# Per-sample fp32 Gram matrices in the column tiles of the TensorE array, in place of 128 x 128 products of split operands

## The chip, the cores and the metric

The kernel runs on one core of one Trainium2 chip. The metric is the device time of one execution in microseconds (us), the median over several runs.

## The reference

The program is a recommendation tower: 26 embedding lookups per sample, the dot products of all pairs of the 27 vectors (26 embeddings and the dense vector), and three dense layers.

```python
# B = 2048 samples, D = 128, 26 tables (rows 1000 to 125000), all fp32
e = stack([tbl_f[ids[:, f]] for f in range(26)], axis=1)          # B x 26 x 128
combined = concatenate([e, r_dense_x[:, None, :]], axis=1)        # B x 27 x 128
interact = einsum('bfd,bgd->bfg', combined, combined)             # B x 27 x 27
z = interact[:, triu_i, triu_j]                                   # B x 351
h = concatenate([z, r_dense_x], axis=1)                           # B x 479
h = maximum(h @ W_top1 + b_top1, 0)                               # 512
h = maximum(h @ W_top2 + b_top2, 0)                               # 256
y = h @ W_top3                                                    # B x 1
```

## The kernel before, in words

A batch is 256 samples, two tiles (t = 0, 1) of 128; there are 8 batches (`ITERS`). The first, the second and the last are written out, batches 2 to 6 run in a hardware loop (its branch is line 491). The order of work within a batch is a list written out by hand (`FIRST`, `ORDER`, `LAST`); TensorE (PE), ScalarE (ACT) and VectorE (DVE) walk the same list, and each does its own part of every entry, in order. The layers of a batch run within the next batch's list.

- **Gathers** (L353, POOL). 18 of the 26 features are fetched by indirect DMA, one instruction per feature and tile, 36 a batch, 288 in all, into `emb[t]`. There is one buffer for each t: the gathers for tile t of a batch wait until the transposes of that tile of the batch before are done (`s_group`).
- **`turn`** (L398). PE transposes the gathered features, four at a time (the fifth group has two), into one of two PSUM banks `group_ps`; ACT writes the group as fp32r into the high half of `embT` (L524), DVE subtracts (L692) and writes the rest into the low half. A feature is thus held as high + low.
- **`pick`** (L387). The other 8 features come from tables of 1000 rows kept in SBUF, also as high and low parts: DVE makes a one-hot matrix (L675), PE multiplies 8 chunks of the high table and 8 of the low one with it, into the left and right half of a bank, and ACT copies both halves (128 x 512).
- **`dense`**: the dense vector, high by ACT and low by DVE (L754).
- **`gram`** (L419). For each group of four samples (a quad, 32 of them in a tile) one matmul: the stationary operand is the high part of the four samples, 4 x 32 columns; the moving one the high and low parts of the same four, 2 x 4 x 28 columns. Of the 128 x 224 result only the four diagonal blocks are used. A tile takes 8 steps of 4 quads, with two PSUM buffers; ACT (L524) and DVE (L711) copy the blocks out to `grams`, shared out by the list `GRAM_SHARES`.
- **After step 7** DVE transposes `grams[:, t]` in blocks of 32 x 32 (L719), so that samples lie on partitions. **`add`** (L733, L736): DVE writes the 351 pairs of a sample to `z`, as high x high plus high x low (7 instructions), and then adds low x high (7 more).
- **`pairs`** (L430): PE transposes `z` in 3 blocks, ACT copies it to `zT`. **`layer`** 0 to 6 (L442, L451, L459): the dense layers in fp32, with ACT's relu between. One fp32 matmul of the code appears as two weight loads and two matmuls in the trace. **`early`** 0 to 6 in `LAST` are the same layers for tile 0 of the last batch alone; those for tile 1 end the program.

Of the kernel before, what the change touches and what calls it, by code (L numbers as in the profile page):

```python
# [26 lines left out]
GSLOTS = FEATS + 1  # L27
GCOLS = 2 * GSLOTS - 2
LOW0 = GSLOTS - 1
# [5 lines left out]
STEPS = 8  # L35
# [33 lines left out]
    ("gram", 0, 1), ("onehot", 0), ("gram", 0, 2), ("gram", 0, 3), ("gram", 0, 4), ("onehot", 1), ("turn", 1, 0),  # L69
    ("turn", 1, 1), ("gram", 0, 5), ("turn", 1, 2), ("gram", 0, 6), ("turn", 1, 3), ("turn", 1, 4), ("gram", 0, 7),  # L70
    ("gram", 1, 0), ("gram", 1, 1), ("add", 0), ("gram", 1, 2), ("gram", 1, 3), ("gram", 1, 4), ("gram", 1, 5),
    ("gram", 1, 6), ("gram", 1, 7), ("pairs", 0),
]
ORDER = [
    ("onehot", 2), ("pick", 0), ("ids", 1), ("add", 1), ("pick", 1), ("turn", 0, 0), ("onehot", 3), ("pick", 2),
    ("pairs", 1), ("turn", 0, 1), ("turn", 0, 2), ("layer", 0), ("dense", 0), ("turn", 0, 3), ("onehot", 4),
    ("pick", 3), ("onehot", 5), ("turn", 0, 4), ("ids", 0), ("onehot", 6), ("layer", 1), ("onehot", 7), ("onehot", 0),
    ("pick", 4), ("pick", 5), ("pick", 6), ("pick", 7), ("turn", 1, 0), ("gram", 0, 0), ("gram", 0, 1),
    ("turn", 1, 1), ("turn", 1, 2), ("gram", 0, 2), ("gram", 0, 3), ("layer", 2), ("gram", 0, 4), ("gram", 0, 5),
    ("turn", 1, 3), ("turn", 1, 4), ("gram", 0, 6), ("gram", 0, 7), ("layer", 3), ("gram", 1, 0), ("gram", 1, 1),  # L80
    ("layer", 4), ("add", 0), ("gram", 1, 2), ("gram", 1, 3), ("layer", 5), ("onehot", 1), ("gram", 1, 4),
    ("gram", 1, 5), ("layer", 6), ("gram", 1, 6), ("gram", 1, 7), ("pairs", 0),
]
LAST = [
    ("pick", 0), ("ids", 1), ("add", 1), ("turn", 0, 0), ("pick", 1), ("pairs", 1), ("onehot", 2), ("turn", 0, 1),
    ("turn", 0, 2), ("layer", 0), ("onehot", 3), ("turn", 0, 3), ("turn", 0, 4), ("layer", 1), ("pick", 2), ("onehot", 4),
    ("pick", 3), ("dense", 0), ("onehot", 5), ("turn", 1, 0), ("layer", 2), ("pick", 4), ("onehot", 6), ("turn", 1, 1), ("pick", 5),
    ("onehot", 7), ("layer", 3), ("pick", 6), ("pick", 7), ("turn", 1, 2), ("gram", 0, 0), ("gram", 0, 1), ("layer", 4),
    ("gram", 0, 2), ("turn", 1, 3), ("gram", 0, 3), ("layer", 5), ("gram", 0, 4), ("turn", 1, 4), ("gram", 0, 5),
    ("layer", 6), ("gram", 0, 6), ("gram", 0, 7), ("gram", 1, 0), ("gram", 1, 1), ("add", 0), ("gram", 1, 2),  # L90
    ("gram", 1, 3), ("pairs", 0), ("gram", 1, 4), ("early", 0), ("gram", 1, 5), ("early", 1), ("gram", 1, 6),
    ("early", 2), ("gram", 1, 7), ("early", 3), ("early", 4), ("early", 5), ("early", 6),
]

GRAM_SHARES = [1, 2, 0, 2, 2, 2, 1, 1, 1, 2, 1, 0, 1, 2, 2, 2]
NSHARES = sum(map(bool, GRAM_SHARES))

# [4 lines left out]


def turns(order):
    return [e for e in order if e[0] == "turn"]
# [54 lines left out]
def dlrm_tower(nc, dense_x, ids, picked_ids, tables, w1_pairs, w1_dense, b1, w2, b2, w3, out):  # L160
# [6 lines left out]
    with ExitStack() as ctx:  # L167
# [3 lines left out]
        def sem(name):  # L171
# [4 lines left out]
        HIGH, LOW = 0, 1  # L176
        embT = sb("embT", [P, TPI, QUADS, 2, 4, FPAD], F32R)
# [8 lines left out]
        grams = sb("grams", [P, 2, GCOLS, FPAD])  # L186
# [10 lines left out]

        staged = [buf[0:ROWS, at:at + CHUNKS * D] for buf, size in (
            (grams.rearrange("p r x f -> p (r x f)"), 2 * GCOLS * FPAD), (zT.rearrange("p c b -> p (c b)"), KC * NB),
# [6 lines left out]
        gram_ps = [ctx.enter_context(nc.psum_tensor(f"gram_ps{k}", [P, 2, 512], F32)) for k in range(2)]  # L206
# [18 lines left out]
        s_feat_high = sem("s_feat_high")  # L225
        s_feat_low = sem("s_feat_low")
# [33 lines left out]
        def _(sp):  # L260
# [43 lines left out]
            def alongside(i, first):  # L304

                landed(i, 0)
                load_ids(i + 1, 0)
                sp.wait_ge(s_onehot, i * NP_ + HALF)  # L310
                load_pids(i + 1, 0)
                sp.wait_ge(s_feat_low, i + 1)
                load_feat(i + 1)

                landed(i, 1)
                load_ids(i + 1, 1)
                if first:
                    load_weights()
                sp.wait_ge(s_onehot, i * NP_ + NP_)
                load_pids(i + 1, 1)  # L320
                if not first:
                    sp.wait_ge(s_h1, i * 2)
# [41 lines left out]
        def _(pe):  # L364
            pe.wait_ge(s_ident, 1)

            def wait_bank(i, n, order, prev):
# [3 lines left out]
                holder = order if n >= 2 else prev  # L371
                before = banked(holder)[n - 2]
                if before[0] == "turn":
                    pe.wait_ge(s_low, i * NTURNS + (turns(holder).index(before) + 1 - (NTURNS if n < 2 else 0)))
                else:
                    pe.wait_ge(s_out, i * NGROUPS + (n - 1))

            def pick(i, order, prev, k):
# [22 lines left out]
            def gram_step(i, order, prev, t, m):  # L401

                if m == 0:

                    pe.wait_ge(s_out, i * NGROUPS + complete(banked(order), t))
                    pe.wait_ge(s_low, i * NTURNS + complete(turns(order), t))
                    pe.wait_ge(s_feat_low, i + 1)
                    if not prev and t == 0:
                        pe.wait_ge(s_pads, 1)
                n = t * STEPS + m  # L410
                if prev or n >= 2:

# [384 lines left out]
```

## Time and profile before

| | |
|---|---|
| time, median of 3 runs | 417.3 us (416.14 to 417.69) |
| profiled execution: time / span | 415.53 us / 413.7 us |
| mean granted TensorE clock | 0.955 |
| PE / PEld / DVE / ACT / POOL busy | 85% / 76% / 76% / 67% / 69% |

The span runs from the first to the last instruction of the profiled execution; the time has 1.8 us more around it. PE is the matmul part of TensorE, PEld its weight loads. In the rows a group reads: line, engine, operation, output <- input, shapes, count | busy us, mean ns of one | idle time of the engine just before, and what ended it. In a timeline a row is: start us, length us, engine, line, operation, count, and in brackets the idle time before it with what ended it.

### The profile page before, as it was taken

What the parts mean: (1) busy time and instruction counts of PE and PEld (TensorE: products, weight loads), DVE (VectorE), ACT (ScalarE), POOL (GpSimd) and SP (SyncE); (2) the same over time, 40 slices, a digit from 0 to 9 for tenths busy, and PEclk for the clock granted to TensorE, in tenths of its full rate; (3) what the DMA queues carried; (4) which work ended last, traced back from release to release, by engine and by line L of the source; (5) the groups of instructions that cost most, each with busy time, mean ns of one, the idle gap of its engine ahead of it and who ended that gap; (6) DMA issues with size and microseconds to landing.
All of it is one profiled execution on the core that took longest, in us unless ns stands there. A gap on an engine that the chain in (4) does not pass through costs nothing.

```text
span 413.7 us, 7880 instructions
## 1 busy us (share of the span) xinstructions
PE 353.4 (85%) x2340; PEld 314.1 (76%) x2340; DVE 314.8 (76%) x1027; ACT 278.2 (67%) x593; POOL 284.0 (69%) x295
## 2 busy tenths in 40 slices
PE   0657786899989999898989998989989898999686
PEld 0646675898878887897789886888789777987575
DVE  5387577977898779886998789877989699655660
ACT  2465666667885597668866788559766887458632
POOL 6777777777777777777777777777777777770000
PEclk9988956899999999999999999999999999999689
DMA  6973283233224241323223141314232231220000
GB/s 201 267 174 97 68 226 90 52 116 103 65 52 116 53 115 52 97 69 103 67 55 114 51 115 51 115 51 115 58 81 85 58 109 52 52 63 15 1 1 2
DMA packets 19511, 35.45 MB, mean 86 GB/s; under 512 B 8789, under 2 KB 11357, under 8 KB 19492
## 3 DMA queue, kind: packets, MB, share of 16 engines
q0 software_dynamic: 9216, 18.89, 17.9%
q1 hardware_dynamic: 10276, 16.32, 13.1%
q8 instruction: 10, 0.16, 0.2%
q14 instruction: 9, 0.07, 0.0%
HBM read 35.18 MB, written 0.01 MB: 85 GB/s over the span
## 4 chain that ended last, share of the span: by engine, by line
PE 53%; ACT 16%; DVE 15%; issue 9%; DMA 4%; SPq 2%; DVEq 0%; ACTq 0%
PE group_ps L387 25%; PE mlp_ps L442 11%; PE gram_ps L419 10%; ACT embT L524 8%; ACT grams L524 5%; DVE grams L711 5%; PE group_ps L398 5%; DMA w_sb<-tbl 4%; DVE onehot L675 4%; DVE z L733 3%; DVE z L736 2%; ACT pids L530 2%; SPq L291 1%; DVE grams L719 1%; PE mlp_ps L430 1%
## 5 line engine op out<-in xcount | busy, mean ns | idle before, releaser
L353 POOL DMA_INDIRECT emb<-tbl,idx x288 | 282.1, 980 | 88.3 <-issue 86.8
L524 ACT ACTIVATE embT<-group_ps 128x512 fp32r<-128x512 f32 (+1 forms) x144 | 108.7, 798 | 75.4 <-PE group_ps L387 62.6
L524 ACT ACTIVATE grams<-gram_ps 32x216 f32<-32x216 f32 x336 | 114.2, 340 | 28.6 <-PE gram_ps L419 22.4
L675 DVE TENSOR_SCALAR onehot<-pids 125x256 fp32r<-125x256 f32 x512 | 118.7, 303 | 15.2 <-PE group_ps L387 10.2
L419 PE MATMUL gram_ps<-embT 128*128 128x224 f32 x512 | 91.4, 313 | 20.5 <-DVE grams L711 8.0
L387 PE MATMUL group_ps<-onehot,table_hi 125*128 125x256 f32 x512 | 80.1, 302 | 26.7 <-DVE table_lo L682 14.2
L419 PEld LDWEIGHTS gram_ps<-embT 128*128 128x128 f32 x512 | 72.8, 207 | 39.4 <-issue 13.4
L387 PEld LDWEIGHTS group_ps<-onehot,table_hi 125*128 125x128 f32 x512 | 69.5, 201 | 31.4 <-issue 17.1
L711 DVE COPY grams<-gram_ps 32x216 f32<-32x216 f32 x176 | 67.3, 385 | 16.4 <-PE gram_ps L419 12.6
L692 DVE TENSOR_TENSOR embT<-group_ps,embT 128x512 fp32r<-128x512 f32 (+1 forms) x80 | 48.8, 633 | 38.1 <-ACT embT L524 37.7
L387 PE MATMUL group_ps<-onehot,table_lo 125*128 125x256 f32 x512 | 74.6, 291 | 0.0
L387 PEld LDWEIGHTS group_ps<-onehot,table_lo 125*128 125x128 f32 x512 | 68.9, 200 | 0.0
L442 PE MATMUL mlp_ps<-zT,w_sb 128*128 128x256 f32 (+1 forms) x288 | 63.0, 366 | 0.6 <-ACT zT L524 0.6
L442 PEld LDWEIGHTS mlp_ps<-zT,w_sb 128*128 128x128 f32 x288 | 49.6, 199 | 5.1 <-ACT zT L524 0.8
L398 PE MATMUL group_ps<-ident,emb 128*128 128x128 f32 x288 | 44.6, 284 | 6.1 <-ACT embT L524 3.5
L398 PEld LDWEIGHTS group_ps<-ident,emb 128*128 128x128 f32 x288 | 34.1, 146 | 9.7 <-issue 5.8
L719 DVE STREAM_TRANSPOSE grams<-grams 128x1728 f32<-128x1728 f32 x16 | 31.6, 1978 | 5.4 <-ACT grams L524 4.9
L451 PE MATMUL mlp_ps<-h1T,w_sb 128*128 128x256 f32 (+1 forms) x144 | 31.2, 362 | 2.0 <-ACT h1T L584 1.6
L451 PEld LDWEIGHTS mlp_ps<-h1T,w_sb 128*128 128x128 f32 x144 | 23.9, 191 | 5.6 <-ACT h1T L584 3.5
L530 ACT ACTIVATE pids<-pids,row 128x1024 f32<-128x1024 int32 x16 | 18.0, 1128 | 3.2 <-DMA pids<-picked_ids 3.2
L733 DVE TENSOR_TENSOR z<-grams 128x24 f32<-128x24 f32 (+5 forms) x112 | 19.7, 244 | 0.3
L584 ACT ACTIVATE h1T<-mlp_ps,small 128x256 f32<-128x256 f32 (+1 forms) x36 | 14.1, 445 | 6.4 <-PE mlp_ps L442 6.3
(30 smaller groups left out, 93.3 us busy)
## 6 DMA issues: line engine op xcount, KB each, us to landing
pids<-picked_ids SPq DMA_DIRECT2D x16, 512.0 KB, 3.9
emb<-tbl,idx POOLq DMA_INDIRECT x288, 2.6
grams<-tbl SPq DMA_DIRECT2D x3, 448.0 KB
w_sb<-tbl SPq DMA_DIRECT2D x3, 448.0 KB
feat<-dense_x SPq DMA_DIRECT2D x8, 128.0 KB
zT<-dense_x SPq DMA_DIRECT2D x8, 128.0 KB, 2.1
w_sb<-w_pairs SPq DMA_DIRECT2D x1, 512.0 KB
w_sb<-w SPq DMA_DIRECT2D x1, 512.0 KB
```

The source lines that it names most:

```text
L353: nc.gpsimd.indirect_dma_start(out=emb[t][:, n, :], out_offset=None, in_=tables[f], in_offset=bass.IndirectOffsetOnAxis(ap=idx[t][:, f:f + ...
L387: mm = pe.matmul(group_ps[n % 2][:, r * NB:(r + 1) * NB], part[0:ROWS, k, c, :], onehot[k % OH_BUFS][0:ROWS, c, :], start=(c == 0), stop=( ...
L398: mm = pe.transpose(group_ps[n % 2][:, k * P:(k + 1) * P], emb[t][:, f, :], ident[:])
L419: mm = pe.matmul(products.rearrange("p (s r g) -> p r s g", s=4, r=2), embT[:, t, q, HIGH].rearrange("d s f -> d (s f)"), embT[:, t, q, :, ...
L442: mm = pe.matmul(mlp_ps[:, o * NB + a:o * NB + b], w1_sb[:, c, o * P:(o + 1) * P], zT[:, c, a:b], start=(c == 0), stop=(c == KC - 1))
L451: mm = pe.matmul(mlp_ps[:, o * NB + a:o * NB + b], w2_sb[:, c, o * P:(o + 1) * P], h1T[:, c, a:b], start=(c == 0), stop=(c == O1 - 1))
L524: return nc.scalar.activation(o, x, ACT.Copy)
L675: last = nc.vector.tensor_scalar(onehot[k % OH_BUFS][0:ROWS, c, :], pidf[0:ROWS, k, :], float(c), None, ALU.is_equal)
L692: nc.vector.tensor_tensor(turned_slots(t, g, LOW), turned_group(order, t, g), turned_slots(t, g, HIGH), ALU.subtract).then_inc(s_low, 1)
L711: last = copy(gram_view(t, s, m), gram_block(n, s))
L719: nc.vector.transpose(flat, flat).then_inc(s_gramT, 1)
L733: last = nc.vector.tensor_tensor(pair, pair_view(t, -1, True, *rectangle), pair_view(t, LOW0, True, *rectangle), ALU.add)
```

## The change

All features are kept once, in fp32, in an `embT` without a high and a low half. A Gram is now four matmuls for each quad, one for each sample: 32 stationary columns (27 features and 5 zeros) and 27 moving ones, written to the 32 PSUM partitions of that sample's place in the quad, that is, to one of the four column tiles of the array. A tile takes 2 steps of 16 quads and has a PSUM buffer of its own, `gram_ps[t]`. DVE's block transpose reads these blocks from PSUM and writes `grams`; `square` copies the 351 pairs to `z` (7 instructions). `pick` accumulates the 16 chunks of high and low table in one half bank. ACT's and DVE's copies of Gram blocks, DVE's subtractions and the second set of sums go. The lists are written anew: `turn(0,4)` stands after all picks and right before `gram(0,0)`, `turn(1,*)` after the Grams of tile 0, and in `LAST` the `early` layers stand between the turns of tile 1, before its Grams.

```diff
-STEPS = 8
+STEPS = 2
-    ... ("turn", 0, 4), ("ids", 0), ("onehot", 6), ("layer", 1), ... ("turn", 1, 0), ("gram", 0, 0), ("gram", 0, 1),
-    ... ("layer", 6), ("gram", 1, 6), ("gram", 1, 7), ("pairs", 0),
+    ("square", 1), ("pick", 0), ("ids", 1), ("onehot", 2), ("pick", 1), ("pairs", 1), ("turn", 0, 0), ("onehot", 3),
+    ("pick", 2), ("layer", 0), ("dense", 0), ("turn", 0, 1), ("onehot", 4), ("pick", 3), ("layer", 1), ("onehot", 5),
+    ("pick", 4), ("layer", 2), ("turn", 0, 2), ("onehot", 6), ("pick", 5), ("layer", 3), ("onehot", 7), ("pick", 6),
+    ("ids", 0), ("turn", 0, 3), ("onehot", 0), ("pick", 7), ("layer", 4), ("turn", 0, 4), ("gram", 0, 0),
+    ("gram", 0, 1), ("layer", 5), ("square", 0), ("turn", 1, 0), ("turn", 1, 1), ("layer", 6), ("turn", 1, 2),
+    ("pairs", 0), ("onehot", 1), ("turn", 1, 3), ("turn", 1, 4), ("gram", 1, 0), ("gram", 1, 1),
 # end of LAST
+    ("gram", 0, 1), ("layer", 5), ("square", 0), ("layer", 6), ("turn", 1, 0), ("turn", 1, 1),
+    ("pairs", 0), ("early", 0), ("early", 1), ("turn", 1, 2), ("early", 2), ("early", 3), ("turn", 1, 3), ("early", 4),
+    ("early", 5), ("early", 6), ("turn", 1, 4), ("gram", 1, 0), ("gram", 1, 1),
-        embT = sb("embT", [P, TPI, QUADS, 2, 4, FPAD], F32R)
+        embT = sb("embT", [P, TPI, QUADS, 4, FPAD])
-        gram_ps = [... nc.psum_tensor(f"gram_ps{k}", [P, 2, 512], F32) for k in range(2)]
+        gram_ps = [... nc.psum_tensor(f"gram_ps{t}", [P, QUADS, FPAD], F32) for t in range(TPI)]
 # pick
-                        mm = pe.matmul(group_ps[n % 2][:, r * NB:(r + 1) * NB], part[0:ROWS, k, c, :],
-                                       onehot[k % OH_BUFS][0:ROWS, c, :], start=(c == 0), stop=(c == CHUNKS - 1))
+                        mm = pe.matmul(group_ps[n % 2][:, 0:NB], part[0:ROWS, k, c, :], onehot[k % OH_BUFS][0:ROWS, c, :],
+                                       start=(r == 0 and c == 0), stop=(r == 1 and c == CHUNKS - 1))
 # gram_step
-                    mm = pe.matmul(products.rearrange("p (s r g) -> p r s g", s=4, r=2),
-                                   embT[:, t, q, HIGH].rearrange("d s f -> d (s f)"),
-                                   embT[:, t, q, :, :, 0:GSLOTS], start=True, stop=True)
+                for q in range(m * QPS, (m + 1) * QPS):
+                    for s in range(4):
+                        mm = pe.matmul(gram_ps[t][32 * s:32 * s + FPAD, q, 0:FEATS], embT[:, t, q, s, :],
+                                       embT[:, t, q, s, 0:FEATS], start=True, stop=True)
 # ScalarE
-            def take_gram(i, t, m):
-                ...
-                for s in range(4 - GRAM_SHARES[n]):
-                    last = copy(gram_view(t, s, m), gram_block(n, s))
 # VectorE
-            def low_part(i, order, t, g):
-                ...
-            def take_gram_share(i, t, m):
-                ...
-                nc.vector.transpose(flat, flat).then_inc(s_gramT, 1)
+                nc.vector.transpose(grams[:, t], gram_ps[t].rearrange("p q x -> p x q")[:, 0:FEATS]).then_inc(s_gramT, 1)
-                for term in range(2):
-                    ...
-                            last = nc.vector.tensor_tensor(pair, pair, pair_view(t, LOW0, False, *rectangle), ALU.add)
+                    last = copy(z[:, at:at + n].rearrange("p (n r c) -> p n r c", n=blocks, r=rows),
+                                pair_view(t, blocks, step, f0, rows, g0, cols))
```

## Rows read from the trace of the kernel before

**Rows 1.** The page: busy time of the engines, and 40 slices in tenths.

```profile
PE 353.4 (85%) x2340; PEld 314.1 (76%) x2340; DVE 314.8 (76%) x1027; ACT 278.2 (67%) x593; POOL 284.0 (69%) x295
...
POOL 6777777777777777777777777777777777770000
```

**Rows 2.** Groups by line: the gathers; and from issue to landing.

```profile
L353 POOL DMA_INDIRECT emb<-tbl,idx x288 | 282.1, 980 | 88.3 <-issue 86.8 <-PE group_ps L398 1.2 <-PE group_ps L387 0.3
...
DMA to landing us min/median/max: 2.4/2.6/7.0
```

**Rows 3.** Timeline of POOL: the first gather, the last of batch 6, the very last.

```profile
3.53 1.11 POOL L353 DMA_INDIRECT emb<-tbl,idx  x1 [0.85 <-issue]
...
326.18 0.94 POOL L353 DMA_INDIRECT emb<-tbl,idx  x1 [0.30 <-issue]
...
372.18 0.94 POOL L353 DMA_INDIRECT emb<-tbl,idx  x1 [0.30 <-issue]
```

**Rows 4.** PE's queue at the loop's branch: min/median/max ns, first and last start.

```profile
L491 PEldq COMPARE_BRANCH  x5: 76/213/242, 162.8 to 342.6; - x5
```

**Rows 5.** Timeline of PE in the batch from 207.67 to 252.57 us.

```profile
209.28 1.12 PE L387 MATMUL group_ps<-onehot,table_lo 125*128 125x256 f32 x8
...
213.64 1.21 PE L387 MATMUL group_ps<-onehot,table_hi 125*128 125x256 f32 x8 [0.88 <-ACT embT L524]
...
217.47 1.89 PE L442 MATMUL mlp_ps<-zT,w_sb 128*128 128x256 f32 x8
...
231.45 0.60 PE L398 MATMUL group_ps<-ident,emb 128*128 128x128 f32 x4
233.00 1.15 PE L419 MATMUL gram_ps<-embT 128*128 128x224 f32 x8 [0.94 <-ACT embT L524]
...
250.31 1.02 PE L459 MATMUL mlp_ps<-zT,small 128*1 128x256 f32 x4
```

**Rows 6.** Durations by line: min/median/max ns, first and last start, forms.

```profile
L459 PEld LDWEIGHTS mlp_ps<-zT,small x36: 79/83/85, 115.7 to 411.5; 128*1 128x1 f32 x36
L459 PE MATMUL mlp_ps<-zT,small x36: 270/378/380, 115.7 to 411.6; 128*1 128x256 f32 x28, 128*1 128x128 f32 x8
...
L451 PEld LDWEIGHTS mlp_ps<-h1T,w_sb x144: 186/191/193, 109.4 to 410.2; 128*128 128x128 f32 x144
```

**Rows 7.** PE's queue around one pick, 135.2 to 135.6 us, as rows 4.

```profile
L384 PEldq ALU_OP  x1: 32/32/32, 135.3 to 135.3; - x1
...
L376 PEldq ALU_OP  x1: 32/32/32, 135.4 to 135.4; - x1
```

**Rows 8.** Timeline: the first Gram, and the first pick of batch 1.

```profile
48.55 1.12 PE L419 MATMUL gram_ps<-embT 128*128 128x224 f32 x8 [1.61 <-ACT embT L524]
...
73.25 1.95 PE L387 MATMUL group_ps<-onehot,table_hi 125*128 125x256 f32 x8
```

**Rows 9.** Timeline of the end: the last group's copy, DVE's work on tile 1, the last layers.

```profile
380.10 0.39 ACT L524 ACTIVATE embT<-group_ps 128x256 fp32r<-128x256 f32 x1
...
398.57 1.98 DVE L719 STREAM_TRANSPOSE grams<-grams 128x1728 f32<-128x1728 f32 x1
...
401.83 0.95 DVE L736 TENSOR_TENSOR z<-z,grams 128x176 f32<-128x176 f32 x7
...
402.83 0.55 PE L430 MATMUL mlp_ps<-ident,z 128*128 128x128 f32 x3 [0.21 <-DVE z L736]
...
403.96 3.84 PE L442 MATMUL mlp_ps<-zT,w_sb 128*128 128x128 f32 x32 [0.58 <-ACT zT L524]
408.52 2.05 PE L451 MATMUL mlp_ps<-h1T,w_sb 128*128 128x128 f32 x16 [0.71 <-ACT h1T L584]
411.29 0.60 PE L459 MATMUL mlp_ps<-zT,small 128*1 128x128 f32 x4 [0.71 <-ACT zT L591]
```

**Rows 10.** Windows: length, busy us (instructions) of each engine, granted clock, DMA.

```profile
207.67:252.57 44.90, 41.87 (x288) 36.93 (x287) 38.04 (x128) 33.28 (x73) 34.23 (x36) 1.00 0.30 82
...
385.50:395.50 10.00, 7.83 (x36) 7.57 (x36) 5.54 (x22) 5.02 (x15) 0.00 (x0) 0.50 0.00 0
```

More of the change, by code:

```diff
@@ L26 @@
 FPAD = 32
-GSLOTS = FEATS + 1
-GCOLS = 2 * GSLOTS - 2
-LOW0 = GSLOTS - 1
 D = 128
@@ L68 @@
     ("onehot", 7), ("pick", 6), ("dense", 0), ("turn", 0, 3), ("pick", 7), ("turn", 0, 4), ("gram", 0, 0),
[L69 to L72, printed above, removed]
+    ("gram", 0, 1), ("onehot", 0), ("square", 0), ("onehot", 1), ("turn", 1, 0), ("turn", 1, 1), ("turn", 1, 2),
@@ L73 @@
+    ("pairs", 0), ("turn", 1, 3), ("turn", 1, 4), ("gram", 1, 0), ("gram", 1, 1),
 ]
 ORDER = [
[L75 to L78, printed above, removed]
@@ L83 @@
 ]
 LAST = [
[L85 to L92, printed above, removed]
-]
-GRAM_SHARES = [1, 2, 0, 2, 2, 2, 1, 1, 1, 2, 1, 0, 1, 2, 2, 2]
-NSHARES = sum(map(bool, GRAM_SHARES))
+    ("square", 1), ("pick", 0), ("ids", 1), ("onehot", 2), ("pick", 1), ("pairs", 1), ("turn", 0, 0), ("onehot", 3),
@@ new lines @@
+    ("pick", 2), ("layer", 0), ("dense", 0), ("turn", 0, 1), ("onehot", 4), ("pick", 3), ("layer", 1), ("onehot", 5),
+    ("pick", 4), ("layer", 2), ("turn", 0, 2), ("onehot", 6), ("pick", 5), ("layer", 3), ("onehot", 7), ("pick", 6),
+    ("turn", 0, 3), ("pick", 7), ("layer", 4), ("turn", 0, 4), ("gram", 0, 0),
+    ("gram", 0, 1), ("layer", 5), ("square", 0), ("layer", 6), ("turn", 1, 0), ("turn", 1, 1),
+    ("pairs", 0), ("early", 0), ("early", 1), ("turn", 1, 2), ("early", 2), ("early", 3), ("turn", 1, 3), ("early", 4),
@@ L370, in wait_bank @@
                     return
[L371 to L376, printed above, removed]
+                pe.wait_ge(s_out, i * NGROUPS + (n - 1))
             def pick(i, order, prev, k):
@@ L559, in take_turned @@
                     act.wait_ge(s_gram, i * GSN + (STEPS * (t + 1) - GSN))
[L560 to L572 removed]
+                copy(turned_slots(t, g), turned_group(order, t, g)).then_inc(s_out, 1)
             def pairs_out(i, t):
@@ L748, in iteration @@
                         one_hot(i if what[0] >= OH_BUFS else i + 1, *what, order)
-                    elif kind == "turn":
-                        low_part(i, order, *what)
-                    elif kind == "dense":
-                        dve.wait_ge(s_feat_high, i + 1)
-                        nc.vector.tensor_tensor(feat_slot(LOW), feat_view, feat_slot(HIGH), ALU.subtract).then_inc(s_feat_low, 1)
-                    elif kind == "gram":
-                        t, m = what
-                        if GRAM_SHARES[t * STEPS + m]:
-                            take_gram_share(i, t, m)
-                        if m == STEPS - 1:
-                            turn_gram(i, t)
-                    elif kind == "add":
-                        add_terms(i if what == [0] else before, *what)
+                    elif kind == "gram" and what[1] == STEPS - 1:
+                        turn_gram(i, what[0])
+                    elif kind == "square":
+                        take_pairs(i if what == [0] else before, *what)
             iteration(0, FIRST, None)
```

131 lines of the change are left out of this document (34 added, 97 removed).

## The prediction

> **What bounds the kernel now.** I read the busy shares first. PE has 85% of the span, POOL 69%, yet POOL's slices stand at 7 from start to the 36th of 40 [rows 1]. A gather takes 0.98 us and 0.3 us passes before the next: of POOL's 88.3 us of idle time 86.8 are "issue", 1.5 are waits for PE [rows 2]. So the gather queue runs without a pause from 3.53 to 373.1 us [rows 3]; 288 gathers at (372.18 - 3.53)/287 = 1.285 us, **46.2 us a batch**, and nothing in the change makes one shorter. No version that gathers like this ends before 373.1 + 2.6 us of landing [rows 2, 3] + what hangs on the last gather.
>
> Next the loop: its branch comes at 162.8 and four rounds later at 342.6 [rows 4], **44.95 us a batch** for PE. The last gather of batch 6 goes out at 326.2 [rows 3], PE's loop ends at 342.6: PE is 16 us behind the gathers, in a chain of its own that is just as long as theirs, and catches up by 1.2 us a batch. After the last gather PE needs 40 us more, most of it backlog. So the reader is to see two clocks: gathers give a floor, PE's chain decides how far above it the end lies.
>
> PE's 44.95 us, by bursts: length less one duration, over the gaps [rows 5]. A pick matmul has a pitch of (1.12 - 0.28)/7 = 0.12 us, x128 a batch = 15.4; a transposition (0.60 - 0.27)/3 = 0.11, x42 with those of `z` = 4.6; a layer matmul of 256 columns (1.89 - 0.38)/7 = 0.216, x52 = 11.2 [rows 5, 6]; together 31.2. A Gram matmul: (1.15 - 0.28)/7 = 0.12, x64 = 7.7. Sum 38.9; the other **6.0 us are stalls**, such as 0.94 before the Grams for ACT's copy and 0.88 for a bank [rows 5], and gaps between Gram steps that wait for their copies.
>
> **The change part by part.** *Off PE's path.* ACT loses the Gram copies and half of every pick's copy, DVE the subtractions, the Gram copies, half of the transposed elements and the second set of sums. In a batch ACT is busy 33.3 of 44.9 us and DVE 38.0 [rows 10]; both get more slack, worth only the stalls that they cause. I leave PE 3 us of 6: two waits of 0.94 for the copy before a Gram stay (both Grams now stand right behind a turn), and about 1 us at banks. Bounds 1 and 6.
>
> *Grams.* 64 matmuls a batch become 256 calls. One fp32 matmul is two pairs of weight load and matmul, so 512 pairs a batch, each at a pitch **p** that no row shows. PE's batch is P = 31.2 + 3 + 0.512 p (p in ns). What a pair consists of: loads of 1 and of 128 columns take 83 and 191 ns, 0.85 ns a column, so 32 columns some 27 ns; fp32 streams of 128 and 256 columns take 270 and 378 ns, 0.84 ns a column, so 27 columns 23 ns [rows 6]. Issue is no bound: PE's queue passes a pick's 32 instructions between two entries 0.1 us apart [rows 7].
> - *p = 7 to 14*: the four tiles work side by side. A sample's two loads need 54 ns in its tile; four at once give 54/8 = 7 ns a pair, two at once 14.
> - *p = 28*: loads follow one another whatever the tile, the stream hidden behind them.
> - *p = 51*: load, then stream, nothing overlapped.
> - *p = 110*: the nearest pairs of the trace however far, full ones; no reason but size says that small ones are faster.
>
> I take 14: the operands lie in different column tiles, and the trace already overlaps a load with the stream before it (a pick's load of 128 columns, 107 ns, and its stream fit in 120 ns [rows 5, 6]); I don't take 7, because instructions are issued in order and a sample's second pair stands before the next sample's first.
>
> Against this stands a rule of the Trainium skill (TensorE: Matmul & The Clock Gate, Part 3): weight loads overlap running matmuls only if they use another row group. All four samples use all rows, so it would give load plus stream, p = 51. The trace disagrees for full matmuls, which share their rows too: 120 ns, not 107 + 107. The page on array packing (the Trainium skill, TensorEngine Tiling (Array Packing), Key Properties) says that different tiles load and multiply in parallel; no row here shows tiles.
>
> *With p = 14* P = 41.4 us, below the gathers' 46.2, so PE's lag melts and the gathers bound it. Batch 0 first: its first Gram starts at 48.5, batch 1's first pick at 73.25 [rows 8]. In place of these 24.7 us stand 2 x 3.6 us of Grams, 18 transpositions (2.0) and some 3 of waits: batch 1 starts at about 60. Six batches of 41.4 would end at 308, while the gathers of batch 6 end later; so PE waits for them.
>
> *The end* [rows 3, 9]: the last gather of batch 6 lands at 326.2 + 2.6 = 328.8; two transpositions 0.4, ACT's copy 0.4, Gram 1 3.6: `LAST` starts at 333.2. Up to `turn(1,4)` it has 31.2 of work, Gram 0 3.6, the `early` layers 3.84 + 2.05 + 0.60 = 6.5, and waits that I put at 4: 45.3 in all, so it comes there at 378.5. The last gather has landed by 374.8, so PE is late by 4 here and it sets the end. Then turn and copy 0.8, Gram 1 3.6, DVE's block transpose 1.0 (half of the 1.98 for half the elements; from PSUM with a stride, so 0.5 to 2), seven copies 0.95 (as the second sums), and from the transposition of `z` to the end what stood there before, 413.7 - 402.8 = 10.9: **395.7**. With the 1.8 us around the span 397.5, and the median of the runs shown is 1.8 above the profiled execution: **399 us**.
>
> *At nothing:* SP's wait for the dense vector is released by ACT instead of DVE, earlier, and a load hidden by a whole batch. `turn(0,4)` moves behind all picks; POOL's first gather of the next batch waits for it, but it stands some 12 us of PE work before `turn(1,4)`, which itself waits for gathers; if PE is the bound, POOL's wait costs nothing either. Behind `turn(1,g)`, now waiting for gathers in PE's queue, stand `pairs(0)`, `layer` 6 and Gram 1; the layers' next part is due only after the next picks. The copies to `z` might stretch gathers from 0.94 to the longer 1.11 seen at the start [rows 3]: 16 times two gathers, 5 us at worst, none at best as much DVE work goes; I take 0.
>
> **The rivals.** If PE is the bound the span is 60 + 7 P + 20: seven batches, then `early` with its waits (7.5) and the tail of 12.8. It meets the gathers' 395.7 at P = 45.1, p = 21, and the 413.7 of before at P = 47.7, p = 26.
> - *Loads one by one*, p = 28: P = 48.5, span 420, **423 us**. For it: one load path is all that the rows show. Against it: nothing measured.
> - *No overlap within a row group*, p = 51: P = 60.3, span 502, **506 us**, slower; the one mechanism that puts the change clearly on the other side, and it decides from p = 26 on. Against it: the picks' 120 ns.
> - *A floor of a full pair*, p = 110: P = 90.5, span 714, **717 us**. Against it: issue is fast [rows 7], and load and stream scale with columns [rows 6].
> - *The clock.* In the 10 us from 385.5, with Gram steps and small layer matmuls and PE busy 78%, the granted clock was 0.50, the level of 1.2 GHz; in the loop, busy 93%, it was 1.00 [rows 10]. Small Grams and waits for gathers could bring it down in each batch. Two stretches of 10 us at half speed put off 5 us of work each: P = 51.4, span 440, 444 us; short ones cost nothing, as the gathers leave 5 us. So **399 to 444 us**.
> - *The gain is hidden anyway*: PE's saving ends at the gathers. That is in the sum; with p = 7 only 4 x 3.6/2 us of the end's Grams could still go, and 395 comes out.
>
> **How the numbers follow.** Side by side (p below 21) 0.52; loads one by one 0.19; no overlap 0.12; floor 0.04; clock 0.13. Its own range, the likeliest case has 389 (waits of 1 us, p = 7, gathers' gaps shorter) to 408 (the end at half clock: its 6.5 us of layer matmuls double). The 8 in 10 range goes from 389 to 445, and leaves out no overlap, the floor and the tails. Half a per cent is about what can be told from no change here (the three runs lie 0.4% apart). Faster: 0.52, a fourth of loads one by one (p of 22 to 25 instead of 28), half of the clock: 0.62. Same 0.06. Slower 0.32.
>
> **What would show it.** Right: Gram pairs in bursts with a pitch near 14 ns; PE in the loop idle before transposes for DMA landings; the loop at 46 us a batch, paced by gathers at 1.28 us; the last gather near 372 and some 23 us behind it. Wrong: a pitch above 26 ns and a loop over 47.7 us, POOL with waits for PE; a granted clock of 0.5 in the loop; gathers that got longer.

## The result, and the profile after

The changed kernel takes **409.55 us** (median of 4 runs, 408.88 to 410.34) where the kernel before took 417.5 (4 runs in the same session): ratio **0.983, 95% interval 0.980 to 0.985**. So it is faster, by about 8 us; the forecast was 18. The profiled execution is that of 408.88 us, span 406.6. In its line numbers L328 is the gathers, L357 the picks, L368 the transpositions, L382 the Gram pairs, L392 the transposition of `z`, L404, L413 and L421 the layers, L475 ACT's copies, L607 the one-hots, L629 DVE's block transpose and L639 the copies to `z`.

The page and its groups by line, which answer to [rows 1, 2]; "q8 instruction" is the queue of instruction fetches (packets, MB, share; 10 and 0.16 MB before):

```profile
PE 335.0 (82%) x5924; PEld 297.2 (73%) x5924; DVE 159.2 (39%) x651; ACT 137.9 (34%) x257; POOL 286.0 (70%) x295
...
POOL 5877777777777777776777777777777777777000
...
q8 instruction: 23, 0.38, 0.4%
...
L328 POOL DMA_INDIRECT emb<-tbl,idx x288 | 285.3, 991 | 90.4 <-issue 86.2
...
L382 PE MATMUL gram_ps<-embT 128*32 128x27 f32 x4096 | 57.0, 200 | 31.0 <-issue 18.1
```

DVE and ACT lost half of their work, as they were meant to. The 4096 Gram pairs (a pair is a weight load with its matmul) are busy for 57.0 us, 13.9 ns each on average. Two things are new: 18.1 us of "issue" before Gram pairs, and gathers that sum to 285.3 us where they were 282.1 [rows 2].

Timeline of POOL, answering to [rows 3]: a gather of batch 1, the last of batch 6, the very last; then DVE at the first of them:

```profile
53.84 2.42 POOL L328 DMA_INDIRECT emb<-tbl,idx  x1 [0.30 <-issue]
...
330.66 0.94 POOL L328 DMA_INDIRECT emb<-tbl,idx  x1 [0.30 <-issue]
...
376.27 0.94 POOL L328 DMA_INDIRECT emb<-tbl,idx  x1 [0.31 <-issue]
```

```profile
51.99 1.86 DVE L607 TENSOR_SCALAR onehot<-pids 125x256 fp32r<-125x256 f32 x8
53.77 0.76 DVE L639 COPY z<-grams 128x176 f32<-128x176 f32 x7
54.45 1.69 DVE L607 TENSOR_SCALAR onehot<-pids 125x256 fp32r<-125x256 f32 x8
```

The last gather goes out 4.1 us later than before, that of batch 6 4.5 us later. The gather that takes 2.42 us instead of 0.94 begins with the first copy to `z`, inside a run of 23 DVE instructions without a pause; it ends at 56.26, where that run has just ended. The only other two above 2 us begin at 102.31 and 199.46, in the one-hots that follow such copies at once, and end 0.8 us behind the last of them. Such a wait is not the rule: behind the first 18 gathers 112 begin inside an unbroken run of DVE instructions, and the other 109 of these took at most 1.07 us; more than half ended before their run did.

PE's queue at the loop's branch (as [rows 4]), and windows of a loop round and of two stretches of the end (as [rows 10]; the clock stands behind the POOL column):

```profile
L453 PEldq COMPARE_BRANCH  x5: 76/213/242, 163.0 to 338.1; - x5
```

```profile
207.00:249.00 42.00, 39.39 (x734) 34.87 (x734) 18.53 (x80) 15.77 (x30) 32.09 (x33) 1.00 0.30 83
385.90:392.50 6.60, 2.60 (x256) 2.39 (x256) 1.26 (x3) 0.38 (x1) 0.00 (x0) 1.00 0.02 5
392.50:399.30 6.80, 5.56 (x25) 5.17 (x26) 0.60 (x7) 1.12 (x3) 0.00 (x0) 0.50 0.00 0
```

Timeline of PE: a Gram in the loop, Gram 1 of batch 6, the start of `LAST`, and the end, which answers to [rows 9]:

```profile
320.65 3.67 PE L382 MATMUL gram_ps<-embT 128*32 128x27 f32 x256 [0.64 <-ACT embT L475]
...
334.19 4.07 PE L382 MATMUL gram_ps<-embT 128*32 128x27 f32 x256 [0.47 <-ACT embT L475]
338.29 1.18 PE L357 MATMUL group_ps<-onehot,table_hi 125*128 125x256 f32 x8
...
385.42 0.44 PE L368 MATMUL group_ps<-ident,emb 128*128 128x128 f32 x2
386.33 1.76 PE L382 MATMUL gram_ps<-embT 128*32 128x27 f32 x182 [0.47 <-ACT embT L475]
390.32 0.84 PE L382 MATMUL gram_ps<-embT 128*32 128x27 f32 x74 [2.23 <-issue]
393.16 0.90 PE L392 MATMUL mlp_ps<-ident,z 128*128 128x128 f32 x3 [1.99 <-DVE z L639]
394.64 6.08 PE L404 MATMUL mlp_ps<-zT,w_sb 128*128 128x128 f32 x32 [0.58 <-ACT zT L475]
401.43 2.05 PE L413 MATMUL mlp_ps<-h1T,w_sb 128*128 128x128 f32 x16 [0.72 <-ACT h1T L523]
```

A Gram in the loop is one stretch of 3.67 us: read as the prediction reads bursts (length less one duration of 0.20, over the gaps), a pitch of 13.6 ns. The very last has a hole of 2.23 us that no semaphore explains, but the 182 pairs ahead of the hole have a pitch of (1.76 - 0.20)/181 = 8.6 ns. By the starts of the single matmuls the loop's Gram has five breaks of 0.1 to 0.3 us, 1.1 us in all, too short to be listed as idle time; the last Gram has none beside its hole. What makes these breaks stays open. The first layer at the end takes 6.08 us where it took 3.84 [rows 9], for most of it (to 399.3) at a granted clock of 0.50.

The forecast's span was 395.7 us, 10.9 below the 406.6 measured. Step by step:

| step | forecast | measured | later by |
|---|---|---|---|
| `LAST` starts | 333.2 | 338.3 | 5.1, of it 4.5 the gather of batch 6 and 0.5 a Gram of 4.07 us |
| to `turn(1,4)` | 45.3 | 47.1 | 1.8, of it 1.39 a hole in Gram 0 |
| turn, copy | 0.8 | 0.9 | 0.1 |
| Gram 1 | 3.6 | 4.83 | 1.2, with the hole of 2.23 |
| transpose and copies on DVE | 1.95 | 2.0 | 0.05 |
| from `z`'s transposition to the end | 10.9 | 13.4 | 2.5, the clock |

Three causes had to be tested: the gathers (T1), the holes (T2) and the clock at the end (T3); and whether the 13.9 ns are the column tiles' doing or a lucky number.

### The profile page after: what moved, and what is told of

The parts are those of the page before. It is cut to its first block, busy times and chain, and to the rows that moved or that the text cites. A ratio compares the mean times of both kernels' runs of the same rounds, so it can differ in the third digit from the quotient of the medians.

```text
span 406.6 us, 13907 instructions
## 1 busy us (share of the span) xinstructions
PE 335.0 (82%) x5924; PEld 297.2 (73%) x5924; DVE 159.2 (39%) x651; ACT 137.9 (34%) x257; POOL 286.0 (70%) x295
## 4 chain that ended last, share of the span: by engine, by line
PE 65%; issue 11%; POOL 10%; ACT 6%; DMA 5%; SPq 2%; DVE 1%; ACTq 0%; POOLq 0%; DVEq 0%
PE group_ps L357 28%; PE mlp_ps L404 13%; PE gram_ps L382 12%; POOL emb L328 10%; PE mlp_ps L413 6%; DMA w_sb<-tbl 4%; PE group_ps L368 4%; ACT embT L475 4%; PE mlp_ps L421 2%; SPq L266 1%; PE mlp_ps L392 1%; ACT zT L530 1%; DMA emb<-tbl,idx 1%; ACT zT L475 1%; DVE onehot L607 0%
## 5 line engine op out<-in xcount | busy, mean ns | idle before, releaser
L328 POOL DMA_INDIRECT emb<-tbl,idx x288 | 285.3, 991 | 90.4 <-issue 86.2
L607 DVE TENSOR_SCALAR onehot<-pids 125x256 fp32r<-125x256 f32 x512 | 118.0, 301 | 83.5 <-PE group_ps L357 56.9
L475 ACT ACTIVATE embT<-group_ps 128x256 f32<-128x256 f32 (+1 forms) x144 | 82.2, 587 | 158.4 <-PE group_ps L357 118.0
L357 PE MATMUL group_ps<-onehot,table_hi 125*128 125x256 f32 x512 | 83.2, 308 | 24.7 <-DVE table_lo L614 12.7
L357 PEld LDWEIGHTS group_ps<-onehot,table_hi 125*128 125x128 f32 x512 | 71.3, 203 | 30.2 <-issue 23.4
L382 PE MATMUL gram_ps<-embT 128*32 128x27 f32 x4096 | 57.0, 200 | 31.0 <-issue 18.1
L382 PEld LDWEIGHTS gram_ps<-embT 128*32 128x32 f32 x4096 | 48.1, 114 | 42.1 <-issue 31.2
L357 PE MATMUL group_ps<-onehot,table_lo 125*128 125x256 f32 x512 | 76.1, 294 | 0.0
L629 DVE STREAM_TRANSPOSE grams<-gram_ps 128x864 f32<-128x864 f32 x16 | 17.3, 1083 | 139.9 <-PE gram_ps L382 139.9
L357 PEld LDWEIGHTS group_ps<-onehot,table_lo 125*128 125x128 f32 x512 | 70.4, 203 | 0.0
L404 PE MATMUL mlp_ps<-zT,w_sb 128*128 128x256 f32 (+1 forms) x288 | 63.0, 367 | 1.4 <-ACT zT L475 1.4
L404 PEld LDWEIGHTS mlp_ps<-zT,w_sb 128*128 128x128 f32 x288 | 50.1, 201 | 6.5 <-ACT zT L475 2.0
L368 PE MATMUL group_ps<-ident,emb 128*128 128x128 f32 x288 | 44.5, 280 | 5.5 <-DMA emb<-tbl,idx 4.7
L368 PEld LDWEIGHTS group_ps<-ident,emb 128*128 128x128 f32 x288 | 34.6, 143 | 13.5 <-issue 6.6
L413 PE MATMUL mlp_ps<-h1T,w_sb 128*128 128x256 f32 (+1 forms) x144 | 33.1, 377 | 1.0 <-ACT h1T L523 1.0
L413 PEld LDWEIGHTS mlp_ps<-h1T,w_sb 128*128 128x128 f32 x144 | 25.0, 198 | 4.3 <-ACT h1T L523 1.4
L530 ACT ACTIVATE zT<-mlp_ps,small 128x256 f32<-128x256 f32 (+1 forms) x18 | 7.1, 447 | 53.3 <-PE mlp_ps L413 53.3
L639 DVE COPY z<-grams 128x24 f32<-128x24 f32 (+5 forms) x112 | 13.6, 203 | 1.1
L392 PE MATMUL mlp_ps<-ident,z 128*128 128x128 f32 x48 | 8.7, 293 | 3.7 <-DVE z L639 3.7
L475 ACT ACTIVATE zT<-mlp_ps 128x384 f32<-128x384 f32 x16 | 8.1, 505 | 9.8 <-PE mlp_ps L392 9.8
```

The costliest lines, as they stand in the source:

```text
L328: nc.gpsimd.indirect_dma_start(out=emb[t][:, n, :], out_offset=None, in_=tables[f], in_offset=bass.IndirectOffsetOnAxis(ap=idx[t][:, f:f + ...
L357: mm = pe.matmul(group_ps[n % 2][:, 0:NB], part[0:ROWS, k, c, :], onehot[k % OH_BUFS][0:ROWS, c, :], start=(r == 0 and c == 0), stop=(r == ...
L368: mm = pe.transpose(group_ps[n % 2][:, k * P:(k + 1) * P], emb[t][:, f, :], ident[:])
L382: mm = pe.matmul(gram_ps[t][32 * s:32 * s + FPAD, q, 0:FEATS], embT[:, t, q, s, :], embT[:, t, q, s, 0:FEATS], start=True, stop=True)
L404: mm = pe.matmul(mlp_ps[:, o * NB + a:o * NB + b], w1_sb[:, c, o * P:(o + 1) * P], zT[:, c, a:b], start=(c == 0), stop=(c == KC - 1))
L413: mm = pe.matmul(mlp_ps[:, o * NB + a:o * NB + b], w2_sb[:, c, o * P:(o + 1) * P], h1T[:, c, a:b], start=(c == 0), stop=(c == O1 - 1))
```

## The experiments

**Are the tiles what makes a pair cheap?** All four samples go to column tile 0 (with one memset of the banks at the start), so the Grams of three samples in four are overwritten or missing:

```
-  mm = pe.matmul(gram_ps[t][32 * s:32 * s + FPAD, q, 0:FEATS], embT[:, t, q, s, :],
+  mm = pe.matmul(gram_ps[t][0:FPAD, q, 0:FEATS], embT[:, t, q, s, :],
```

> All four samples' Grams go to column tile 0 (the rows of sample 0 in PSUM), so the Grams of samples 1 to 3 of each four are overwritten or missing; the instruction count, shapes and order are those of the changed kernel. Theory A (the 14 ns of a pair comes from the four column tiles working side by side): a pair costs about twice as much, 28 ns, PE needs about 7 us more per batch and the time is about 434 us (the changed kernel's 409.6 plus the 24 us that the prediction put between 14 and 28 ns). Rival B (weights load beneath the previous matmul whichever tile it is): within 1 us of 409.6.

Measured 453.35 us (452.92 to 453.54), ratio to before 1.089 [1.087, 1.092]. The Gram's group, the loop's branch, and a row of the gathers' waits:

```profile
L382 PE MATMUL gram_ps<-embT 128*32 128x27 f32 x4096 | 133.6, 192 | 13.6 <-ACT embT L475 10.3 <-issue 3.3
...
L453 PEldq COMPARE_BRANCH  x5: 76/213/242, 172.5 to 375.8; - x5
...
  PE group_ps L368: 25.3, 6
```

A pair costs 133.6/4096 = 32.6 ns in one tile, 13.9 in four: theory A, though with 32.6 where it had 28, and so with 453 us where it had 434. Without breaks the difference is larger: a Gram in this run's loop takes 8.28 us (at 353.58), (8.28 - 0.19)/255 = 31.7 ns a pair, against the 8.6 above, a factor of 3.7. So the four tiles work side by side, nearly all four at once, and 13.9 is no pitch but an average over quick stretches and breaks. One rival no run separates: in this run the four samples also write the same addresses. The loop's rounds take (375.8 - 172.5)/4 = 50.8 us; the prediction's 31.2 + 3 + 0.512 x 32.6 gives 50.9. With PE as the bound the formula holds, and the gathers now wait for PE, 25.3 us. With pairs so slow, only 3.3 us of "issue" are left before them.

**Holes and the last batch.** In one run the last batch goes through the loop (on all engines, its MLP at the end at 256 columns), in the other the same order is written out behind the loop:

```
-  with pe.Fori(2, ITERS - 1) as i:
+  with pe.Fori(2, ITERS) as i:
       iteration(i, ORDER, ORDER, i - 1)
-  iteration(ITERS - 1, LAST, ORDER, ITERS - 2)
...
-  layer(ITERS, part, TILE, NB)
+  layer(ITERS - 1, part)
```

> The last batch goes through the hardware loop in the loop's order, and its MLP runs at its end for all 256 samples at once; nothing of the result is left out. Theory T2 (Gram pairs that are written out wait for instruction fetches): the Gram stretches of the last batch take 3.7 us each, as in the other rounds of the loop, without a gap inside over 1 us (now 5.1 and 4.8 us with gaps of 1.4 and 2.2). Together with about 6.5 us of early layers that no longer stand ahead of the last Gram, and about 4 us more for layers of 256 columns at the end, that makes 403.5 to 407 us. Rival (the gaps have to do with the last batch's waits for ACT or DVE, not with fetches): the gaps stay, and the time is 407 to 410 us.

> The same order as in the run before, but with the last batch written out behind the loop, on every engine. Theory T2: gaps of 1 to 2.5 us inside the last batch's Gram stretches are there again, and the time is 1.5 to 4 us above that of the run with the batch in the loop. Rival: both take the same time within 0.5 us and show the same gaps.

Measured 408.78 us (408.62 to 410.48), ratio 0.983 [0.981, 0.986], in the loop; 410.82 (409.51 to 412.47), ratio 0.987 [0.985, 0.990], written out. PE in the loop version (last Gram, first layer), its waits for "issue" (total us, times, longest), and the granted clock ahead of the layer and in it:

```profile
381.69 3.63 PE L385 MATMUL gram_ps<-embT 128*32 128x27 f32 x256 [0.47 <-ACT embT L477]
...
388.83 9.45 PE L407 MATMUL mlp_ps<-zT,w_sb 128*128 128x256 f32 x32 [0.58 <-ACT zT L477]
...
PE gram_ps L385 <- issue: 15.2, 8, 4.3
...
384.00:388.00 4.00, 1.98 (x103) 1.70 (x95) 1.86 (x8) 0.00 (x0) 0.00 (x0) 0.50 0.00 0
388.00:395.00 7.00, 6.42 (x20) 5.10 (x19) 0.00 (x0) 0.62 (x2) 0.00 (x0) 0.61 0.00 0
```

PE in the written-out version:

```profile
380.55 1.70 PE L385 MATMUL gram_ps<-embT 128*32 128x27 f32 x106 [0.47 <-ACT embT L478]
383.35 1.93 PE L385 MATMUL gram_ps<-embT 128*32 128x27 f32 x128 [1.11 <-issue]
386.81 0.54 PE L385 MATMUL gram_ps<-embT 128*32 128x27 f32 x22 [1.53 <-issue]
...
PE gram_ps L385 <- issue: 17.6, 10, 4.3
```

The same order, the same waits: two holes written out, none in the loop, 6.8 us of Gram against 3.63, both at a granted clock of 0.50. The eight holes that the loop version still has lie in the first two batches, which are written out, and in the loop's first round. T2 holds as far as that; the 2 us between the medians lie inside the forecast band, but the two intervals overlap. The page lists 17 instruction fetches (0.28 MB) in the loop version and 23 (0.38 MB) in the other. The loop version missed its 403.5 to 407: I had 4 us for the wider layers at the end, and they meet the low clock.

**The clock at the end.** 14 matmuls of the picks' shape, whose product nobody reads, fill PE's wait for DVE:

```
+  for k in range(14):
+      pe.matmul(group_ps[k % 2][:, 0:NB], table_hi[0:ROWS, 0, k % CHUNKS, :],
+                onehot[0][0:ROWS, k % CHUNKS, :], start=True, stop=True)
   pairs(ITERS - 1, 1)
```

> 14 matmuls of the picks' shape, whose product is not used, stand on PE between the last Gram and the transposes of z, in the 2 us in which PE waits for DVE. Theory T3 (the wait is what drops the granted clock to 0.50 under the last layers, and that costs 2.2 us: 32 matmuls in 6.1 us where they took 3.8 at the end of the kernel before): the granted clock stays at 1.00 to the end, the first layer takes 3.8 us, and the time falls by 1 to 2 us, to 407.5 to 408.5. Rival (the clock was due to fall whatever PE does there): granted 0.50 again, and 409.6 to 410.5, the 14 matmuls being partly on the path.

> The last batch in the hardware loop (as in the second experiment) and the 14 unused matmuls between the last Gram and the transposes of z (as in the fourth). If both causes were read rightly (no fetch gaps in the last Grams, and the wait for DVE is what halves the clock), the three layers of 256 columns, which took 9.45, 3.72 and 1.02 us at granted 0.50, take about 5, 2.5 and 0.8, and the time falls by about 6 us against the second experiment's 408.8, to 402 to 404 us. Rival: the layers of 256 columns stay at 0.50 (the waits for ACT between them drop the clock again), and it stays at 407 to 409.

PE behind the last Gram of the first of these, and the windows of its end:

```profile
389.32 1.94 PE L457 MATMUL group_ps<-onehot,table_hi 125*128 125x256 f32 x14
391.38 0.55 PE L392 MATMUL mlp_ps<-ident,z 128*128 128x128 f32 x3
392.51 3.84 PE L404 MATMUL mlp_ps<-zT,w_sb 128*128 128x128 f32 x32 [0.58 <-ACT zT L478]
...
388.50:392.50 4.00, 3.25 (x91) 2.78 (x91) 1.86 (x8) 0.49 (x1) 0.00 (x0) 1.00 0.01 4
392.50:402.30 9.80, 6.49 (x52) 5.76 (x52) 0.00 (x0) 2.14 (x7) 0.00 (x0) 1.00 0.01 2
```

The clock stays at 1.00 (2.4 GHz) to the end and the layer is back at 3.84 us, as forecast. The time alone doesn't settle it: 408.8 us, but 404.41 to 410.5, ratio 0.980 [0.976, 0.984]; the profiled run is the fastest. Together with the last batch in the loop it does: 404.43 us (402.63 to 405.72), ratio **0.971 [0.968, 0.974]**, 4.4 us below the loop version alone and clear of its interval. It lies just above the 402 to 404 that I expected. Its first layer takes 7.17 us instead of 9.45:

```profile
388.01 7.17 PE L407 MATMUL mlp_ps<-zT,w_sb 128*128 128x256 f32 x32 [0.58 <-ACT zT L480]
...
388.00:395.00 7.00, 6.99 (x32) 6.00 (x32) 0.00 (x0) 0.84 (x2) 0.00 (x0) 1.00 0.00 0
```

The expectation's 5 us for that layer was too low; the other layers were not slow before, 3.72 and 1.02 us in both. These two profiles say less than the times: in the loop version the clock was at 0.50 from 379.9 on, when PE had been waiting for the last gathers, and in the profile with the unused matmuls it was back at 383.9, before the first of them at 384.87. The plainer pairs are the changed kernel with and without them (3.84 and 6.08 us for the first layer) and, of the runs below, the one with the copies on ACT with and without them (3.84 and 6.01). T3 holds.

**The gathers.** One-hots of 8 columns (then DVE holds nothing up for long), the copies to `z` on ACT, and the changed kernel again:

```
+  cols = 8 if order else NB
   for c in range(CHUNKS):
-      ... tensor_scalar(onehot[k % OH_BUFS][0:ROWS, c, :], pidf[0:ROWS, k, :],
+      ... tensor_scalar(onehot[k % OH_BUFS][0:ROWS, c, 0:cols], pidf[0:ROWS, k, 0:cols],
```

```
   # DVE's iteration
-  elif kind == "square":
-      take_pairs(i if what == [0] else before, *what)
   # ACT's iteration
+  elif kind == "square":
+      take_pairs(i if what == [0] else before, *what)
```

> Behind the first three one-hots, each one-hot is formed for 8 of its 256 samples only, so the picked rows of the other samples are stale; PE, ACT and the queues do all their work. Theory T1 (gathers that start beneath a run of DVE instructions wait for the run's end, which is how the last gather came 4.1 us later than in the kernel before): no gather behind the first 18 takes over 1.4 us, the stretch from gather 36 to gather 252 shrinks from 279.4 us to 273 to 276, the last gather is issued at 370 to 373, and the time falls to 403 to 406. Rival (the gathers are later for another reason, PE's release of their buffers or chance): the stretch stays within 1.5 us of 279.4 and the time within 2 us of 409.6.

> The 14 copies of z per batch, which the change put on DVE, are made by ACT at the same place of the order, but for the last tile's; nothing is left out. T1, if it is the new copies that hold up gathers: the gathers above 2 us that begin with a z copy beside them (at 53.8 us) are gone, the last gather comes 1.3 to 3 us earlier, and the time is 406 to 408.5. Rival (the runs of one-hots, which both kernels have, hold them up, and their place against the gathers is what changed): as many gathers above 2 us as now, and 409 to 411, ACT's longer pass included.

> The changed kernel once more, unchanged, on the chip of this call's other runs. If the 4.1 us by which its last gather came later than in the kernel before belong to the kernel, the last gather is issued at 375 to 378 again, and the time is 409 to 410.5; if they were chance of one execution, at 371 to 374, with single times spread over more than 4 us.

The gathers with short one-hots: all of them, and the last; and PE's last turn there:

```profile
L328 POOL DMA_INDIRECT emb<-tbl,idx x288 | 274.9, 954 | 89.4 <-issue 86.6 <-DMA idx<-ids 1.9 <-PE group_ps L368 0.9
...
364.88 0.94 POOL L328 DMA_INDIRECT emb<-tbl,idx  x1 [0.30 <-issue]
...
376.29 0.44 PE L368 MATMUL group_ps<-ident,emb 128*128 128x128 f32 x2
```

With the copies on ACT, and then of the changed kernel again:

```profile
L328 POOL DMA_INDIRECT emb<-tbl,idx x288 | 280.9, 975 | 91.2 <-issue 85.9 <-PE group_ps L368 3.5 <-DMA idx<-ids 1.7
...
372.74 0.94 POOL L328 DMA_INDIRECT emb<-tbl,idx  x1 [0.31 <-issue]
```

```profile
L328 POOL DMA_INDIRECT emb<-tbl,idx x288 | 285.9, 993 | 89.3 <-issue 86.3 <-DMA idx<-ids 1.8 <-PE group_ps L368 1.2
...
375.75 0.94 POOL L328 DMA_INDIRECT emb<-tbl,idx  x1 [0.30 <-issue]
```

Short one-hots: 399.68 us (399.18 to 402.31), ratio 0.962 [0.958, 0.965], below what I expected. The stretch from gather 36 to gather 252 takes 270.1 us (279.4 in the changed kernel), 1.25 a gather, and the last goes out 11.4 us earlier. PE, at its last turn 8.9 us behind the landing (364.88 + 2.5), is then the bound; so the time falls by less than the gathers gain. One gather above 1.4 us behind the first 18 was left, beside DVE's subtraction for a low table.

Copies on ACT: 406.8 us (404.81 to 409.88), against 409.72 (408.11 to 413.59) for the unchanged kernel beside it; ratios 0.978 [0.974, 0.982] and 0.986 [0.982, 0.990], which touch. The last gather tells it apart: no gather above 2 us, and 372.74, where the kernel before had 372.18 [rows 3]. In the six profiles with the copies on DVE, whole one-hots and fp32 Grams in four tiles it lies at 374.6 to 378.0; in the three with the copies on ACT at 371.8 to 372.8. What the 19th to the 252nd gather took above 0.945 us each sums to 8.2 to 10.7 us in the six and to 5.4 to 6.6 in the three (7.1 in the kernel before). The 21 gathers above 2 us of the six all begin in copies to `z` or within 0.4 us behind them, where eight one-hots follow without a pause, and end 0.1 or 0.8 us behind the last of these. So T1 holds for gathers that begin there, and the copies that the change put on DVE make these waits. For runs of DVE instructions in general, as T1 was worded, it does not hold: next to plain one-hots a gather of the changed kernel took 1.07 us at most.

**All together, and half the pairs.** The copies on ACT and the unused matmuls, with the last batch in the loop or in its own order; and `embT` in bfloat16:

```
-  embT = sb("embT", [P, TPI, QUADS, 4, FPAD])
+  embT = sb("embT", [P, TPI, QUADS, 4, FPAD], mybir.dt.bfloat16)
```

> The copies of z on ACT (but for the last tile's), the last batch in the hardware loop, and the 14 unused matmuls ahead of the last transposes: the three cures together. If they are independent, the 2.9 us of the copies on ACT come on top of the fifth experiment's 404.4: 400.5 to 402.5 us, with the last gather at 372 to 375. Rival (PE, 6 us behind the gathers at the end, takes the gain back): 403.5 to 405.

> The copies of z on ACT (but for the last tile's) and the 14 unused matmuls, with the last batch written out in its own order as in the changed kernel. The copies took 2.9 us off, the clock is worth 2.2 us less the matmuls: 404 to 405.5 us if independent, so 2 to 4 us more than with the last batch in the loop. Rival (the written-out order with its early layers is worth as much as its fetch gaps cost): 401 to 403.5.

> embT in bfloat16, so that each sample's Gram is one load and one matmul rather than two of each; the Grams lose fp32 precision. Half of the Gram instructions and of their code is gone. If gathers set the middle of the kernel and PE only its end, the 28 us of Gram time that go (2048 pairs of 13.9 ns) give back only the last batch's share, 3.6 us, and the fetch gaps' 2 to 3.6: 402 to 406 us. Rival (PE is the bound in every batch): 28 us less, 380 to 385. The gaps inside the written-out Gram stretches should fall to half or less of their sum (now some 18 us in all).

In the loop **402.45 us** (399.3 to 404.57), ratio 0.966 [0.962, 0.971]; in its own order 403.61 (402.52 to 406.4), ratio 0.970 [0.966, 0.974]. Both beat the changed kernel and, by 3.4 and 3.0%, the one before. The gain of the copies on ACT is smaller here than alone (2.0 us against 2.9), and which of the two orders is better stays open: their intervals overlap. The first lies within its 400.5 to 402.5, the second between its two forecasts.

The kernel in bfloat16 took 402.35 us (399.77 to 404.39). Its Gram's group and waits:

```profile
L382 PE MATMUL gram_ps<-embT 128*32 128x27 bf16 x2048 | 26.2, 185 | 14.6 <-ACT embT L475 9.9 <-issue 2.1
...
PE gram_ps L382 <- issue: 2.1, 2, 2.0
```

PE's Gram time falls by 31 us (57.0 to 26.2) and the kernel's by 7: PE is not the bound in the middle. It now waits 17.6 us for gathers, and in the loop's later rounds the granted clock was 0.50 for some 10 us each (190 to 200, 238 to 247.8, 285.6 to 295.6); the time fell all the same. The holes fall from 18.1 us to 2.1, with 15 instruction fetches instead of 23: they go with the number of written-out pairs and, by the run in one tile, with the pairs' pace.

## Why the direction was right and the size wrong

**Right.** The price of a pair, 14 ns forecast and 13.9 measured on average, and that the column tiles make pairs cheap. That the number is met so well is luck: the prediction took 14 for two tiles at once and rejected 7 for four, because instructions are issued in order; unbroken stretches run at 8.6 ns, near the 7, and breaks bring the average to 13.9. The rule of the Trainium skill that the prediction weighed (TensorE: Matmul & The Clock Gate, Part 3: a load overlaps only with matmuls of another row group) would have made 51 ns; the trace disagrees, even in one tile, with 32.6. With the page on array packing (the Trainium skill, TensorEngine Tiling (Array Packing), Key Properties), by which different tiles load and multiply in parallel, the trace agrees: 8.6 ns against 31.7. PE's batch: 41.4 us forecast, rounds of 42.2 to 46.0 in the loop behind its first, the last of them waiting for gathers. That PE's lag melts, and that PE sets the end from a few us behind the last landing: forecast 4, measured 385.42 - (376.27 + 2.6) = 6.5. The lag melted later than in the sum: the loop's first branch comes at 163.0, not at 60 + 2 x 41.4 = 142.8, and PE waits for gathers only from 287 us on; the 20 us of slack in the sum covered that. DVE's block transpose (1.0) and copies (0.95) were right to a tenth.

The rivals *loads one by one*, *no overlap* and *a floor of a full pair* are ruled out by the pitch. *The clock* as the prediction put it, low in each batch, didn't come: it was 1.00 from 167.4 to 334.4 us. It was 0.50 in five stretches of 3 to 7 us between 54 and 167 us, in one from 334.6 to 337.8, under Gram 1 of batch 6 (4.07 us), and at the end. The low clock at the end stood in the prediction's range for the likeliest case (408 us) and not in its sum.

**Wrong: the gain, 18 us forecast, 8 measured.** Three terms of the sum were mis-sized, and all three erred the same way.

1. *"The copies to `z` might stretch gathers ... 5 us at worst ... I take 0."* The gather that releases `LAST` goes out 4.5 us later. Of these 1.8 are longer gathers behind the first 18; 1.7 are longer gathers among the first 18, before any copy to `z`; 0.9 is a wait for PE at the first gather of batch 4 (1.25 us where 0.30 is usual). With the copies on ACT that gather goes out at 327.2, in the unchanged kernel beside it at 330.2: the copies are worth some 3 us, and the last gather is then where the sum had put it. The reason that I gave for 0, that much DVE work goes, was too weak: in the kernel before no gather that begins in a copy from PSUM (L711) or a subtraction (L692) took over 0.95 us, and of what went only the first sums to `z` (L733, up to 1.97) and the dense vector's subtractions (L754, up to 1.29) stretched any. What came is a run of copies from SBUF to SBUF at the end of one run of one-hots and the start of another. The Trainium skill states the rule (SBUF — State Buffer, Who interferes with whom): a DVE copy or `tensor_scalar` in a two-port mode and a GpSimd instruction exclude each other from the port pair that they share, for the whole instruction. No row shows the mode; on the waiting the trace agrees, with 2.42 us for a gather that otherwise takes 0.94; not on its length, for a copy or a one-hot there lasts some 0.5 us at most.
2. *The Grams at 3.6 us each in `LAST`*, and behind them *"Issue is no bound"*, read from the queue of one pick. That is right for pairs in the loop (3.5 to 4.1). Written out, the last two took 5.1 and 4.8, for holes of 1.39 and 2.23 us; 2.6 us of the table's excess (1.39 and 1.2). That the holes are instruction fetches was argued from what the runs show: none in the loop after its first round, more where code is written out, nearly none where it is halved, and in all six profiles that have `LAST` as it is, fp32 and four tiles, a hole of the last Gram at the same place, behind pair 182. No row ties a hole to a fetch, so that cause stays open.
3. *"From the transposition of `z` to the end what stood there before."* The layers are the same, but PE reaches them after 6.6 us in which it was busy for 2.6, and finds the clock at 0.50: 2.5 us. Before, the `early` layers stood in that wait (PE was busy for 5.2 of the 6.8 us from 396.0 to 402.8, at 1.00); the change had moved them ahead of the Grams.

The first two Grams, batch 1 and the loop's first round have holes too (10 in all, 18.1 us, the longest 4.0). They put PE off, but it waits for gathers again by batch 6 (1.65 and 1.87 us at its last turns), so they cost the end at most the 0.9 us for which the gathers of batch 4 waited for PE; that was read from the trace, not tried.

## What to carry to other kernels

A schedule that is "unchanged" must be priced against the new neighbours: list which DVE instructions will run beside the gathers, and which of them follow each other without a pause, before copying the gather times from the old trace. A price that comes out as forecast is not yet its mechanism: read the pitch of unbroken stretches too, not only busy time over count. When an operation becomes many small ones, count its instructions twice, once in the loop and once in written-out code, and expect the written-out copies at the end of the path to be slower. And when PE's wait ahead of a tail of layers grows, price that tail at both levels of the clock; a few unused matmuls in the wait can be worth more than they take.

## What the runs showed of the hardware

- Column tiles: pairs of a 128x32 load and a 27-column stream in fp32 follow each other at 8.6 ns in an unbroken stretch when neighbours go to different column tiles, at 31.7 ns when all go to one (there with the same addresses). Breaks included they cost 13.9 and 32.6 ns on average.
- Runs of small pairs have holes in code that runs once and in a loop's first round: 7 to 11 holes of up to 5.3 us, with 17 to 24 fetches, in the runs with fp32 in four tiles; at 32.6 ns a pair 3.3 us of them were left, with half the pairs 2.1. That the fetches make the holes is not shown.
- Where eight one-hots follow the copies to `z` without a pause, a gather that begins in the copies or just behind them can take 2.1 to 2.4 us instead of 0.94; elsewhere in runs of one-hots a gather of the changed kernel took at most 1.07. With short one-hots the 288 gathers took 274.9 us instead of 285.3, 10 us less than in the changed kernel and 7 less than in the one before [rows 2].
- The granted clock at the end went to 0.50 behind a stretch in which PE was busy for 2.6 of 6.6 us, and stayed at 1.00 where 1.9 us of its wait were filled, in two pairs of profiles.
